# Embedding's transposes two tiles late, a bias addition on ScalarE, routing in pairs of pieces, and six query couples moved into the pooled stages

## What was changed

- Embedding: the transposes of the normalised tile t run after the product of tile t + 2, not t + 1. ScalarE's copies of tile t - 2 stand ahead of the norm of tile t, and VectorE's low parts are two tiles behind as well. Three of the four preparation steps of the pooled weights move from the key loop into this loop.
- Pooled bias: the first pooled product's addition of its bias, nine couples, is an activation on ScalarE (`ky_act`) behind the square, not an operation on VectorE.
- Query: six of the 18 couples are projected, raised and mapped in the seams ahead of pooled stages 1 and 2, three in each, into buffers that are free there. The couples' order changes, and the loop after stage 2 has 12.
- Routing: in the shared expert's blocks 1 to 8 the pieces run two to a block (block 3 has none), so the last piece falls in block 8 and not 14. The prefix product moves from block 5 to block 3.

```diff
-        PREFIX_AT = 5
+        F_VARS = 3, 2, 1
+        SEAM = 3
+        Q_ORDER = [c * COUPLES for c in range(CHUNKS)] + [c * COUPLES + j for j in range(1, COUPLES) for c in range(CHUNKS)]
+        PREFIX_AT = 3
+        LATE = 5
+        ROUTING = {1: (1, 2), 2: (3, 4), 4: (6, 7), 5: (8, 9), 6: (10, 11), 7: (12, 13), 8: (14,)}
...
+        def seam_buffer(s):
+
+            return (ksq[:, 0, :, :], ksq[:, 1, :, :], kg[:, 1, :, :])[s % 3]
...
         def ksq_act(act, i, m):
             P, n, at = ks[i], F_CHUNK[i], map_bank(i, m)
             act.wait_ge(P.y_ps, 4 * (m + 1))
+            if i == 2 and m == 0:
+                act.wait_ge(q_f[3], SEAM)
...
+        def ky_act(act, m):
+            c, j = divmod(m, COUPLES)
+            P, n, at = ks[0], F_CHUNK[0], map_bank(0, m)
+            act.activation(KBUF[0][:, 2 * j:2 * j + 2, c * n:c * n + n], psum[:, at:at + 2, 0:n], ACT.Identity,
+                           bias=bias_of(0)).then_inc(P.y_out, 1)
...
             c, j = divmod(q, COUPLES)
             P, n = ks[i], G_CHUNK[i]
+            if i == 0:
+                dve.wait_ge(P.y_out, q + 1)
             dve.wait_ge(P.rb_ps, q + 1)
...
             act.wait_ge(P.z_out, q + 1)
+            if i and q == 1:
+                act.wait_ge(q_f[3], SEAM * i)
             if i < 2 and q >= 2:
...
             embed(0, 0)
+            embed(0, 1)
             pe.wait_ge(consts_set, 3)
-            for it in range(TILES // 2 - 1):
-                embed(it, 1)
-                turn_x1(it, 0)
-                embed(it + 1, 0)
-                turn_x1(it, 1)
-            embed(TILES // 2 - 1, 1)
+            for t in range(2, TILES):
+                embed(*divmod(t, 2))
+                turn_x1(*divmod(t - 2, 2))
             turn_x1(TILES // 2 - 1, 0)
 
...
+            def project_query(s):
+                if s >= 2 * SEAM + 3:
+                    pe.wait_ge(q_f[3], s - 2)
+                project(wq, q_f[0], Q_BANKS[s % 3], Q_ORDER[s])
+
+            def project_seam(i):
+
+                pe.wait_ge(ks[i].y_out, F_CHUNKS[i] * COUPLES)
+                for s in range(SEAM * (i - 1), SEAM * i - 1):
+                    project_query(s)
+                kb_pe(pe, i, 0)
+                kb_pe(pe, i, 1)
+                pe.wait_ge(ks[i].var_out, F_VARS[i])
+                project_query(SEAM * i - 1)
+
             for i in range(STAGES - 1):
                 count = G_CHUNKS[i] * COUPLES
                 if i:
-                    kb_pe(pe, i, 0)
-                kb_pe(pe, i, 1)
+                    project_seam(i)
+                else:
+                    kb_pe(pe, i, 1)
                 for q in range(count):
                     if q + 2 < count:
                         kb_pe(pe, i, q + 2)
                     pe.wait_ge(ks[i].next_out, (i + 1) * (q + 1))
+                    if i and q == 0:
+                        pe.wait_ge(q_f[3], SEAM)
                     kf_pe(pe, i + 1, q)
                     if q:
                         ks_pe(pe, i + 1, q - 1)
                     if i == 0 and q < PAIRS:
                         pooled_values(q)
                 ks_pe(pe, i + 1, count - 1)
-            for q in range(COUPLES):
-                kb_pe(pe, 2, q)
-
-            for t in range(ALL):
-                if t >= 3:
-                    pe.wait_ge(q_f[3], t - 2)
-                project(wq, q_f[0], Q_BANKS[t % 3], t)
+            project_seam(2)
+            kb_pe(pe, 2, 2)
+
+            for s in range(2 * SEAM, ALL):
+                if s < 2 * SEAM + 3:
+                    pe.wait_ge(q_f[3], s - 2)
+                project_query(s)
...
-            for t in range(TILES):
+            def tokens_high(t):
                 b, cols = t % 2, slice(t * TILE, (t + 1) * TILE)
-                norm1(t, b)
                 act.wait_ge(x1T_ps, t + 1)
...
+            for t in range(TILES):
+                if t >= 2:
+                    tokens_high(t - 2)
+                norm1(t, t % 2)
...
+            tokens_high(TILES - 2)
+            tokens_high(TILES - 1)
+
+            def exp_query(s):
+
+                act.wait_ge(q_f[0], s + 1)
+                if s < 2 * SEAM:
+                    buffer = seam_buffer(s)
+                else:
+                    act.wait_ge(q_f[3], max(s - 1, 2 * SEAM))
+                    buffer = kg[:, s % 2, :, :]
+                at = Q_BANKS[s % 3]
+                act.activation(buffer, psum[:, at:at + 2, 0:CHUNK], ACT.Exp, bias=log_scale_minus1[:, :],
+                               scale=1.0 / SCALE).then_inc(q_f[1], 1)
 
...
                     ksq_act(act, 0, m)
+                    ky_act(act, m)
             for t in range(ALL):
                 exp_couple(k_f, k_f[4], 4 + 2 * (t % 2), t)
...
                 else:
                     r_part(act, E_FIRST[2], 0, K3, F.var_out, 1)
+                act.wait_ge(F.sums, 2 * COUPLES * F_CHUNKS[i + 1])
+                act.wait_ge(ks[i].next_out, (i + 1) * count)
+                for s in range(SEAM * i, SEAM * (i + 1)):
+                    exp_query(s)
             act.preload_act_table(ACT.Gelu)
             for q in range(COUPLES):
                 kg_act(act, 2, q)
             act.preload_act_table_set(LN_EXP_TABLES)
-            for t in range(ALL):
-                exp_couple(q_f, q_f[3], Q_BANKS[t % 3], t)
+            for s in range(2 * SEAM, ALL):
+                exp_query(s)
 
 
             def vw_copy(g):
...
-                elif k == PREFIX_AT + 1:
+                elif k == LATE + 1:
                     prefix_copy()
                     scan(L, SA, 1)
-                elif k == PREFIX_AT + 2:
+                elif k == LATE + 2:
                     scan(SA, SB, 2)
...
+                dve.bn_aggr(mv1[:, b, :], stats[:, b, :]).then_inc(ln1_stat, 1)
+                if t >= 2:
+                    tokens_low(t - 2)
+                    dve.wait_ge(x1T_ps, t - 1)
+                if t < 3:
+                    prepare(t)
+                if t in LOW_AT:
+                    weights_low(LOW_AT.index(t))
+                dve.wait_ge(ln1_act, t * 2 + 2)
+                dve.wait_ge(ln1_stat, t + 1)
+                dve.tensor_scalar(x1row[:, b, :], resid[:, t, :], mv1[:, b, 0:1], rs1[:, b:b + 1],
+                                  ALU.subtract, ALU.mult).then_inc(x1_ready, 1)
+            tokens_low(TILES - 2)
+            tokens_low(TILES - 1)
...
             for t in range(ALL + 1):
-                if t >= 4:
-                    pooled_y(t - 4)
                 if t >= 6:
                     pooled_var(t - 6)
                 if t < ALL:
                     finish_map(k_f, kg[:, t % 2, :, :], 4 + 2 * (t % 2), t)
                     pool_couple(t)
-                if t == ALL:
-                    pooled_y(ALL - 3)
-                prepare(t)
+                if t == 0:
+                    prepare(3)
                 if t in (7, 9, 11):
                     dve.wait_ge(x1T_ready, 2 * TILES + 4)
                     pooled_rows(t // 2 - 3)
             r_cols(dve, 0, 1, 0, CHUNK)
-            pooled_y(ALL - 2)
             kvar_dve(dve, 0, 2)
             kz_dve(dve, 0, 0)
-            pooled_y(ALL - 1)
             kz_dve(dve, 0, 1)
+
+            def finish_query(s):
+                c, j = divmod(Q_ORDER[s], COUPLES)
+                at = Q_BANKS[s % 3]
+                dve.wait_ge(q_f[1], s + 1)
+                dve.scalar_tensor_tensor(out=q_y[:, 2 * j:2 * j + 2, c * CHUNK:(c + 1) * CHUNK],
+                                         in0=seam_buffer(s) if s < 2 * SEAM else kg[:, s % 2, :, :], scalar=SCALE,
+                                         in1=psum[:, at:at + 2, 0:CHUNK], op0=ALU.min, op1=ALU.max).then_inc(q_f[3], 1)
 
             for i in range(STAGES):
                 n, count = G_CHUNK[i], G_CHUNKS[i] * COUPLES
...
                     kz_dve(dve, i, 1)
+                    for s in range(SEAM * (i - 1), SEAM * i):
+                        finish_query(s)
                 if i < STAGES - 1:
                     for q in range(count):
                         if q >= 2:
...
-            for t in range(ALL):
-                c, j = divmod(t, COUPLES)
-                finish_map(q_f, q_y[:, 2 * j:2 * j + 2, c * CHUNK:(c + 1) * CHUNK], Q_BANKS[t % 3], t)
+            for s in range(2 * SEAM, ALL):
+                finish_query(s)
 
...
-                if k:
-                    routing(k)
+                for piece in ROUTING.get(k, ()):
+                    routing(piece)
```

More of the change, by code:

```diff
@@ L1697, in routing @@
                     weights()
-                elif k == PREFIX_AT + 1:
+                elif k == LATE + 1:
                     prefix_copy()
                     scan(L, SA, 1)
-                elif k == PREFIX_AT + 2:
+                elif k == LATE + 2:
                     scan(SA, SB, 2)
                     scan(SB, SA, 4)
-                elif k == PREFIX_AT + 3:
+                elif k == LATE + 3:
                     scan(SA, SB, 8)
                     scan(SB, SA, 16)
```

(39 more changed lines are left out.)

## The program it belongs to

```python
h = patches @ W_proj.T + b_proj                 # 2304 tokens x 192
x = layernorm(h)
q, k, v = heads(x @ Wq), heads(x @ Wk), heads(x @ Wv)   # 12 heads of 64
q, k = elu(q) + 1, elu(k) + 1
kc, vc = k, v
for i in range(3):                              # pooled stages
    kc = gelu(ln(mean_of_pairs(kc) @ pool_W[i] + pool_b[i]))
    vc = mean_of_pairs(vc)
kv = einsum(kc, vc);  out = (q @ kv) / (q @ sum(kc) + 1e-6)
for i in (2, 1, 0):
    out = gelu(ln(out @ exp_W[i] + exp_b[i]))
h = h + out @ Wo + bo
x = layernorm(h)
scores = sqrt(softplus(x @ gate_w));  two = top_k(scores + gate_bias, 2)
h = h + expert(x, shared) + sum(weight_e * expert(x, e) for e in two)
```

## Where the time went without the edit

| | value |
|---|---|
| median of three runs | 912.08 us (908.38 to 915.96) |
| the profiled execution's own time | 909.22 us |
| its span in the trace | 907.5 us |
| TensorE (PE) busy | 740.8 us, 82% |
| VectorE (DVE) busy | 658.6 us, 73% |
| ScalarE (ACT) busy | 435.2 us, 48% |
| GpSimd (POOL) busy | 423.8 us, 47% |
| granted TensorE clock, mean | 0.902 |

### Its profile

One profiled execution on the slowest core, in us unless ns is written; L12 is line 12 of the kernel. 1 busy time (PEld: TensorE's weight loads), 2 busy tenths in 40 slices (PEclk: granted clock), 3 DMA queues, 4 the chain that ended last, 5 costly groups with the idle time before them and its releaser, 6 DMA issues.

```text
span 907.5 us, 18718 instructions
## 1 busy us (share of the span) xinstructions
PE 740.8 (82%) x5630; PEld 467.8 (52%) x5630; DVE 658.6 (73%) x1364; ACT 435.2 (48%) x795; POOL 423.8 (47%) x469
## 2 busy tenths in 40 slices
PE   6776688579899787676887879518999999999994
PEld 5663224235677411111766657216666666666663
DVE  4778977855566698696666679105699999999993
ACT  2434356555233677778235534104355555555552
POOL 7598888880122987887500001760023333333332
PEclk9999999669799899697897599658999999999998
DMA  9534444430100144444765700223232222222221
GB/s 342 213 114 123 127 141 121 138 102 1 62 2 1 60 123 133 128 123 133 268 191 238 292 1 14 71 74 64 91 73 36 36 36 36 36 36 36 40 28 18
DMA packets 64568, 88.56 MB, mean 98 GB/s; under 512 B 12688, under 2 KB 50752, under 8 KB 63344
## 3 DMA queue, kind: packets, MB, share of 16 engines
q1 hardware_dynamic: 53744, 69.66, 23.9%
q0 software_dynamic: 9488, 14.73, 8.3%
q10 hardware_dynamic: 1264, 3.17, 0.9%
HBM read 54.23 MB, written 33.31 MB: 96 GB/s over the span
## 4 chain that ended last, share of the span: by engine, by line
PE 60%; DVE 20%; issue 7%; ACT 6%; another core or an unknown queue 4%; DMA 2%; DVEq 0%; ACTq 0%; POOL 0%; POOLq 0%
PE psum L1234 15%; PE psum L1253 7%; PE psum L946 4%; PE psum L1202 4%; PE psum L1243 3%; DVE arena_b L557 2%; PE psum L522 2%; PE psum L1142 2%; PE psum L533 2%; PE psum L1214 2%; PE psum L1039 2%; PE psum L918 2%; PE psum L1086 2%; DVE arena_b L1769 2%
## 5 line engine op out<-in xcount | busy, mean ns | idle before, releaser
L1234 PE MATMUL psum<-arena,xT 128*128 x645 | 160.3, 379 | 1.7 <-ACT xT L1531 1.7
L903 POOL DMA_INDIRECT out<-orow,dest x43 | 77.1, 1792 | 163.0 <-DVE orow L2054 152.7
L2044 DVE SCALAR_TENSOR_TENSOR arena_b<-arena_b 128x256 f16<-128x256 f32 (+1 forms) x258 | 97.8, 421 | 9.7
L1538 ACT ACTIVATE arena_b<-psum 128x256 f32<-128x256 f32 x129 | 49.7, 385 | 111.3 <-PE psum L1234 111.3
L824 POOL TENSOR_TENSOR hidT<-stage,scale 128x512 f16<-128x512 f32 (+1 forms) x81 | 82.9, 1023 | 38.2 <-DMA stage<-in_w 33.7
L828 POOL TENSOR_TENSOR stage<-stage,hidT 128x512 f16<-128x512 f32 (+1 forms) x81 | 91.4, 1128 | 6.3
L826 POOL TENSOR_TENSOR stage<-stage,scale 128x512 f32<-128x512 f32 (+1 forms) x81 | 83.1, 1026 | 6.4
L1253 PE MATMUL psum<-arena,hidT 128*128 x774 | 85.2, 246 | 0.8 <-DVE orow L2054 0.5
L1234 PEld LDWEIGHTS psum<-arena,xT 128*128 128x128 f16 x645 | 61.0, 98 | 47.6 <-issue 1.9
L541 ACT ACTIVATE arena_b<-arena_b,vecs 128x768 f32<-128x768 f32 x54 | 55.6, 1029 | 58.7 <-DVE arena_b L557 58.6
L1543 ACT ACTIVATE hidT<-psum 128x512 f16<-128x512 f16 x129 | 76.8, 596 | 1.3 <-PE psum L1243 1.2
(11 more groups left out here) (244 smaller groups left out, 1460.0 us busy)
## 6 DMA issues: line engine op xcount, KB each, us to landing
stage<-in_w SPq DMA_DIRECT2D x54, 256.0 KB, 2.9
arena<-parts SPq DMA_DIRECT2D x8, 1536.0 KB, 14.0
arena<-in_patches SPq DMA_DIRECT2D x18, 384.0 KB, 8.1
parts<-hidT SPq DMA_DIRECT2D x54, 128.0 KB, 2.4
parts<-stage SPq DMA_DIRECT2D x54, 128.0 KB, 2.4
stage<-in_w SPq DMA_DIRECT2D x27, 192.0 KB, 2.4
arena<-parts SPq DMA_DIRECT2D x8, 576.0 KB, 20.2
xrow<-slots SPq DMA_DIRECT2D x43, 96.0 KB, 1.9
```

The lines of the kernel that those rows point to most:

```text
L903: pool.indirect_dma_start(out[:, :], bass.IndirectOffsetOnAxis(dest[:, m, 0:1], 0), orow[:, m % 2, :], None, compute_op=ALU.add).then_inc( ...
L1234: mm = pe.matmul(bank[u][:, :], xT16[:, b, k, :], w13_all[:, ds(e * 2 * W13 + w * W13 + h * 2 * HIDDEN + u * 512, 512)], start=(k, h, w) = ...
L2044: dve.scalar_tensor_tensor(out=dst, in0=sgate[:, u, :], scalar=SILU_LIMIT, in1=sup[:, u, :], op0=ALU.min, op1=ALU.mult).then_inc(hid_parts, 1)
```

## On the chip

The kernel now needs 2.8% less time.

| | before | changed |
|---|---|---|
| median | 911.15 us (903.13 to 916.18, 10 runs) | 886.35 us (877.99 to 889.57, 10 runs) |
| ratio of the changed kernel to the kernel before | | 0.9724, 95% interval 0.9682 to 0.9765 |
| span of the profiled execution | 907.5 us | 880.1 us |

What follows compares the result with a forecast made beforehand. Up to the query projection's last product, VectorE's queue and chains between engines were taken to set the end. From 912 us, 13 for embedding and keys and 5 for seams came off, 2 for routing were added: 896 us, range 884 to 908.

Steps and rivals of the forecast that it cites:

- VectorE's queue bounds the key loop, and nine additions off it give about 8 us.: Key projection, 62 to 142 us: moving nine wide bias additions to ScalarE takes about 8 us off VectorE's path.
- Two tiles of lag get back only 5 of TensorE's 14.7 us of waiting in embedding, as VectorE becomes the limit.: Embedding: preparation moving in makes VectorE the limit, so 5 of 14.7 us return; with the keys 13 us.
- The seams give 5 us net: 12 off the query loop, 3.5 charged for each seam.: Query stage, 36 us for 18 couples: six fewer remove 12 us, returning in two seams at a price; 5 us net.
- My charge of 3.5 us a seam: Seams ahead of pooled stages 1 and 2: assumed cost of the query couples moved there, 3.5 us each.
- Paired routing loses 4 us in longer blocks and gets 2 back.: Shared expert: paired pieces lengthen blocks beyond TensorE's pace, 4 us lost; an earlier scatter returns 2, net loss 2.
- The 42 us of pause around the scatter stay, only earlier.: Scatter: the 42 us with TensorE busy only 11.3 us remain and merely come earlier.
- The forecast's case for no gain: Whole kernel: embedding loop 8 us longer, seams give nothing, paired routing costs 8 us; about 915 us.
- Its 915 us: Whole kernel: the total forecast if embedding lengthens by 8 us, seams give nothing and paired routing costs 8 us.

## Review

### Why the prediction was right, and which steps missed

The forecast was 896 us with a range of 884 to 908, against 886.35 us measured: the direction held, and the gain was about 25 us where 16 were forecast. **The main cause is that TensorE no longer stands waiting for VectorE ahead of the pooled stages: in embedding for the normalised tile, in the key loop for the bias addition.** With only the new order of the embedding, the moved preparation and the bias addition on ScalarE, the kernel took 0.9763 of the time before (0.9714 to 0.9812), where the whole change took 0.9724 (0.9682 to 0.9765). Of the 19.6 us by which the first pooled values start earlier, 10.0 go when the transposes are put one tile behind again and 8.7 when the addition goes back to VectorE.

- *"VectorE's queue bounds the key loop, and nine additions off it give about 8 us."* Right, mechanism and size. With the addition put back on VectorE the stretch from the first key product to the first pooled values took 70.6 us, not 63.1. The pooled product stood 8.6 us in wait for that addition, and none in the changed kernel. ScalarE had room: it is busy 39.1 of 63 us with the additions.
- *"Two tiles of lag get back only 5 of TensorE's 14.7 us of waiting in embedding, as VectorE becomes the limit."* The limit came as said, VectorE being busy 38.65 of 43 us, but the size was wrong, and this is the term that made the forecast too cautious. The first key product came 10.4 us earlier, and with the transposes one tile behind again 12.6 us later than in the changed kernel. The wait for the normalised tile fell from 14.7 to 4.7 us. VectorE had been busy 36 of 50 us there before, and I charged the preparation as if there were no free time; putting it back in the key loop let the embedding end only 0.6 us earlier, less than kernels that are the same there differ by (1.6 us), and made the key stretch 2.1 us longer.
- *"The seams give 5 us net: 12 off the query loop, 3.5 charged for each seam."* Between the two traces the stretch from the first seam to the core became 5.0 us shorter, but that is luck: both terms were too large, and their errors cancel. The query loop went from 33.6 us for 18 couples to 25.0 for 12, 8.6 us and not 12. The sum took a third off a 36 us window that held more than the loop, and TensorE now stops 3.1 us in the loop for the first couple's map. The part ahead of the loop grew by 3.5 us in this trace, not by 7. Nor does the total confirm it: with the couples behind the pooled stages again the whole took 0.9714 of the time before (0.9644 to 0.9785), no more than with them, within an interval of some 6 us to each side. In eight traces the stretch goes with the granted clock: with the seams 60.9 to 63.6 us where the mean clock was 0.88 to 0.92 of 2.4 GHz, and 66.8 and 69.5 us at 0.80, while without the seams it was 64.8 us at 0.82. My charge of 3.5 us a seam made no difference between the clock's levels; two query couples took 3.44 us at the higher level and 5.12 us where part of them ran at the lower one, ahead of the broadcast that the stage waits for.
- *"Paired routing loses 4 us in longer blocks and gets 2 back."* The mechanism came and the net loss of 2 us did not. In five traces with paired pieces the shared expert's first ten blocks took 35.2 to 35.3 us, in three with single pieces 31.6 to 33.2, and TensorE waits there for VectorE behind the last pairs: 2.7 us lost on the mean. The other 26 blocks, with the pause around the scatter, took 102.9 us on the mean against 105.3, so 2.4 us came back. With single pieces in the changed kernel the whole stretch took 136.0 us against 136.1. Two waits that I had not priced cancel besides: the block that stopped 2.6 us for the prefix copy no longer does, and the earlier prefix product waits 2.1 us for the masks. The whole stretch varies by 4 us among kernels that are the same there, so the 3.0 us by which it is shorter between the two traces of before and after mean nothing.
- *"The 42 us of pause around the scatter stay, only earlier."* Right in the main: in the 60 us from the first scatter on, TensorE stood idle 31.7 us before and 27.0 in the changed kernel, and 27.6 to 31.5 us in the four other kernels with paired pieces. The pause begins some 37 us earlier, counted from the kernel's start, 13 of them because 10 blocks and not 16 start ahead of the scatter.

The forecast's case for no gain supposed an embedding loop 8 us longer. It did not come: ScalarE's copies ahead of the norm cost nothing that a landmark shows. Its 915 us were also added up wrongly, for they still counted the 5 us gained in embedding; without them it is 912 + 8 - 8 + 8 = 920 us.

Of the 25 us, then, about 20 are shown to come from before the pooled stages (139.7 to 119.2 us at the first pooled values with those parts alone). The rest is not settled: the seams may give up to 5 us where the clock stays up, the routing gives nothing that its own stretch shows, and the intervals of the totals can't tell 0.4%.

### What to carry to other kernels

When one engine's queue holds an operation that frees a buffer for another engine, price not only its own time but what stands ahead of it in that queue. Nine additions of 0.94 us took 7.5 us off the path when they went to an engine that could run them at once. A product that waits for a chain over two engines can be laid one more tile behind it, as long as those engines have time left in the loop: 10 of 14.7 us of waiting went. When a forecast of "saved here, paid there" comes out right in its difference, measure both sides: here 12 less 7 was forecast and 8.6 less 3.5 measured. Before a stage's difference of a few microseconds is believed, look at how the same stage varies in traces of kernels that don't differ there (136 to 140 us here), and at the clock granted in it.

### What the runs showed of the hardware

**A short operation of VectorE on SBUF ends with GpSimd's.** The same 128x192 operation of L1853 (float32, both sides in SBUF) took 0.38 us while GpSimd made constants and 1.08 us here while it split weights; between 34.8 and 57 us, with the splitting beside it, it took 0.48 to 1.20 us. The changed kernel's timeline (start us, us, engine) at 21 us:

```profile
21.26 0.38 DVE L1853 TENSOR_SCALAR arena<-resid,mv,rs 128x192 f32<-128x192 f32 x1 [0.16 <-issue]
```

The same timeline from 37 to 40 us, GpSimd's lines beside it:

```profile
36.85 1.51 DVE L1806 SCALAR_TENSOR_TENSOR arena<-arena 64x768 f16<-64x768 f32 x1
37.63 1.63 POOL L847 TENSOR_TENSOR stage<-stage,scale 128x512 f32<-128x512 f32 x1
38.28 1.08 DVE L1853 TENSOR_SCALAR arena<-resid,mv,rs 128x192 f32<-128x192 f32 x1
39.34 1.16 POOL L849 TENSOR_TENSOR stage<-stage,hidT 128x512 f16<-128x512 f32 x1
```

VectorE's ends at 39.36 us, 0.10 us after GpSimd's at 39.26, and GpSimd's next one starts at 39.34. GpSimd's own took 1.63 us, where most of its like took 1.04; it had started under an earlier operation of VectorE (L1806), which ran until 38.36 us. The Trainium skill, "SBUF — State Buffer", section "Who interferes with whom", says that the two engines share a pair of ports and that "Issue order, not op shape, decides who blocks." These lines agree with it. No run here took the splitting away, so what it costs the embedding as a whole was not measured.

**TensorE, VectorE and ScalarE stand still most of the time while GpSimd scatters rows.** The pause stands in all eight traces: it begins about 10 us after the first of 36 scatters and lasts until a few microseconds past the last. In the changed kernel, from 530 to 577 us, TensorE is busy 20.9 us of 47, VectorE 8.6 and ScalarE 7.1. In the changed kernel's timeline ScalarE and VectorE wait in it for something the profile can't name:

```profile
569.40 0.49 ACT L1572 ACTIVATE arena_b<-psum 128x384 f32<-128x384 f32 x1 [11.86 <-remote]
569.40 0.56 DVE L2075 TENSOR_SCALAR arena_b<-psum 128x384 f32<-128x384 f32 x1 [13.42 <-remote]
```

The DMA engines are busy 0.23 of that time on the mean. From the first scatter to the last 47 us pass, and only 6 to 8 blocks, of 2.4 us each elsewhere, start. It came whether 10 blocks had started before the scatter or 16. Its cause was not tried.
